# A decoder's first token stage: its drain reordered, the next stage's query projections and first score product used as filling

**Profile.** How to read it: one execution, slowest core, us unless ns; L and a number is a source line. 1 busy time by engine, 2 the same in 40 slices (tenths; PEclk the granted TensorE clock), 3 DMA queues, 4 the chain that set the end, 5 groups by cost and what they waited for, 6 DMA issues and landing times.

```text
span 1006.8 us, 14178 instructions
## 1 busy us (share of the span) xinstructions
PE 967.9 (96%) x4820; PEld 611.4 (61%) x4820; DVE 609.8 (61%) x1747; ACT 532.0 (53%) x1336; POOL 212.7 (21%) x376
## 2 busy tenths in 40 slices
PE   6899999999999999999999999999997799989997
PEld 3444454544444444545776777777775476867885
DVE  1556555466555555556336888888887434556775
ACT  1455555565655555566454666676764433345552
POOL 0400000000000000002133434343432201126664
PEclk9999999999999999999999999999999999999998
DMA  8210001101011100002211012101010140111100
GB/s 317 122 38 21 17 21 27 37 21 38 21 37 46 57 19 22 22 21 75 77 52 53 17 37 74 54 21 54 1 48 17 29 128 27 43 35 38 44 23 32
DMA packets 25307, 47.40 MB, mean 47 GB/s; under 512 B 2301, under 2 KB 15764, under 8 KB 24340
## 3 DMA queue, kind: packets, MB, share of 16 engines
q1 hardware_dynamic: 25236, 46.50, 13.8%
HBM read 31.80 MB, written 14.68 MB: 46 GB/s over the span
## 4 chain that ended last, share of the span: by engine, by line
PE 92%; DVE 4%; ACT 2%; POOL 1%; issue 1%; DMA 1%; POOLq 0%; SPq 0%; DVEq 0%; ACTq 0%
PE a_ps_o L679 13%; PE a_ps_p L624 12%; PE a_ps_s L646 10%; PE t_ps_c L1372 6%; PE a_ps_p L631 6%; PE t_ps_w L1352 6%; PE t_ps_a L226 5%; PE t_ps_o L1958 3%; PE t_ps_s L1940 3%; PE a_ps_p L664 3%; PE a_ps_o L952 3%; PE a_ps_s L931 3%; PE t_ps_f L1975 2%; PE t_ps_w L1360 2%; PE t_ps_x L1427 1%; PE t_ps_c L1409 1%
## 5 line engine op out<-in xcount | busy, mean ns | idle before, releaser
L748 ACT ACTIVATE a_probs<-a_probs,a_negmax 128x1024 f32<-128x1024 f32 (+7 forms) x256 | 195.2, 763 | 176.3 <-DVE a_negmax L796 176.3
L796 DVE CUSTOM_DVE_ANT_0 a_probs<-a_ps_s,a_hide 128x1024 f32<-128x1024 f32 (+3 forms) x128 | 130.8, 1022 | 61.1 <-PE a_ps_s L646 61.0
L679 PE MATMUL a_ps_o<-a_probs,a_v_s 128*64 128x512 f32 (+3 forms) x768 | 138.0, 494 | 1.4 <-DVE a_v_s L808 1.2
L624 PE MATMUL a_ps_p<-a_xt,a_w 128*128 128x512 f32 x256 | 125.8, 626 | 11.7 <-DMA a_xt<-in_xt 8.0
L646 PE MATMUL a_ps_s<-a_q_t,a_k_t 64*128 64x512 f32 (+3 forms) x512 | 107.1, 535 | 0.0
L679 PEld LDWEIGHTS a_ps_o<-a_probs,a_v_s 128*64 128x64 f32 x768 | 48.4, 136 | 83.6 <-issue 66.6
L624 PEld LDWEIGHTS a_ps_p<-a_xt,a_w 128*128 128x128 f32 x256 | 46.1, 195 | 73.1 <-issue 58.3
L786 DVE TENSOR_TENSOR a_v<-a_ps_p,a_bv 128x512 f32<-128x512 f32 x32 | 22.1, 692 | 86.9 <-PE a_ps_p L631 86.9
L1352 PE MATMUL t_ps_w<-k_wk,t_nt 128*128 128x390 f32 (+1 forms) x192 | 70.6, 517 | 1.4 <-ACT t_nt L1496 1.4
L631 PEld LDWEIGHTS a_ps_p<-a_w,a_xt 128*128 128x128 f32 x512 | 60.8, 192 | 17.0 <-issue 15.8
L1508 ACT ACTIVATE t_pr<-t_ps_w,t_mx 128x78 f32<-128x78 f32 x256 | 60.2, 334 | 17.5 <-DVE t_mx L1620 17.3
(11 more groups left out here) (223 smaller groups left out, 1628.3 us busy)
## 6 DMA issues: line engine op xcount, KB each, us to landing
d_heads<-a_out SPq DMA_DIRECT2D x16, 512.0 KB, 3.0
t_heads<-d_heads SPq DMA_DIRECT2D x8, 1024.0 KB, 5.4
a_w<-in_a_w SPq DMA_DIRECT2D x8, 384.0 KB, 3.9
x_wkv<-in_w_t SPq DMA_DIRECT2D x2, 1024.0 KB, 12.6
t_xb<-in_x SPq DMA_DIRECT2D x8, 256.0 KB, 5.6
d_x<-t_x SPq DMA_DIRECT2D x4, 512.0 KB, 6.9
a_xb<-d_x SPq DMA_DIRECT2D x2, 1024.0 KB, 8.4
d_x<-a_x SPq DMA_DIRECT2D x16, 128.0 KB, 1.7
```

What stands on the lines that cost most here:

```text
L624: mm = pe.matmul(ps_p[:, at], w[:, hp % 2, which, e, :], xt[:, e, b * S + half * HALF:b * S + (half + 1) * HALF], start=e == 0, stop=e == ...
L679: mm = pe.matmul(ps_o[rows, lo:hi], v_s[:, j % PB, rows], probs[:, j % PB, h, lo:hi], start=j == 0, stop=last)
L748: nc.scalar.activation(probs[:, j % PB, h, kt * P:S], probs[:, j % PB, h, kt * P:S], ACT.Exp, bias=negmax[:, m % 2, j, h:h + 1], scale=-1. ...
L796: nc.vector.tensor_tensor_reduce(probs[:, j % PB, h, q0:S], held, hide[:, 0:S - q0], -1.0, 3.4e38, ALU.add, ALU.min, negmax[:, m % 2, j, h ...
```

**Timings so far.**

| what | value |
|---|---|
| time, median of 3 (lowest, highest) | 1009.46 us (1008.29, 1010.76) |
| profiled execution: its own time, its span | 1008.58 us, 1006.8 us |
| TensorE matmul (PE) busy | 967.9 us, 96% of the span |
| VectorE (DVE) busy | 609.8 us, 61% |
| ScalarE (ACT) busy | 532.0 us, 53% |
| GpSimd (POOL) busy | 212.7 us, 21% |
| chain of work that ended last, by engine | PE 92%, DVE 4%, ACT 2%, POOL 1% |
| granted TensorE clock, whole span | 0.992 |

**Task.**

```python
def _layernorm(x, axis=-1, eps=1e-05):
    m = jnp.mean(x, axis=axis, keepdims=True)
    v = jnp.var(x, axis=axis, keepdims=True)
    return (x - m) / jnp.sqrt(v + eps)
...
def _quant_act(x):
    scale = 127.0 / jnp.clip(jnp.max(jnp.abs(x), axis=-1, keepdims=True), EPS, None)
    xq = jnp.clip(jnp.round(x * scale), -128.0, 127.0) / scale
...
def _bitlinear(x, w):
    return jnp.einsum('bsi,oi->bso', _quant_act(x), _quant_weight(w))
h = jax.nn.gelu(_bitlinear(x, w1), approximate=False)
return _bitlinear(h, w2)
...
def _L1_attn_ref(y_all, Wq, bq, Wk, bk, Wv, bv, Wo, bo):
    q = (y_all @ Wq + bq) / jnp.sqrt(jnp.asarray(dk, y_all.dtype))
    k = y_all @ Wk + bk
    v = y_all @ Wv + bv
    scores = jnp.einsum('bid,bjd->bij', q, k)
    scores = jnp.where(causal, scores, -jnp.inf)
    weights = jax.nn.softmax(scores, axis=-1)
    ctx = jnp.einsum('bij,bjd->bid', weights, v)
    return ctx @ Wo + bo
...
x = _layernorm(x + _L0_attn_ref(...))     # x is (2, 1024, 256)
x = _layernorm(x + _L0_xattn_ref(...))
x = _layernorm(x + _L0_ffn_ref(...))
x = _layernorm(x + _L1_attn_ref(...))
x = _layernorm(x + _L1_xattn_ref(...))
x = _layernorm(x + _L1_ffn_ref(...))
```

**Modification.** TensorE's order in the drain is rewritten, and with it the order on ScalarE and VectorE. The first query projection moves into the last turn, behind the score products of tile 15. The first score product of the next stage is issued in two halves of 512 columns at two places. The last tile's hidden products go to banks of their own (`hidden_at`), so that they no longer wait for tile 14's hidden values to be turned. The projections land on other banks. VectorE takes the first masked maximum ahead of tile 14's last residual, and ScalarE the first exponential ahead of tile 14's values. GpSimd waits for the last norm of the stage (`normed[X3N]`) before it clears the two operands.

```diff
     def room(self, j):
-        if j < 2:
-            return self.ps_s[:, 1, j * self.HALF:(j + 1) * self.HALF]
-        if j < self.NPART:
-            return self.ps_s[:, 0, (j - 2) * self.HALF:(j - 1) * self.HALF]
-        return self.ps_t[:, self.HALF:S]
+        if j >= self.NPART:
+            return self.ps_t[:, self.HALF:S]
+        row, half = ((1, 1), (0, 1), (1, 1), (1, 0))[j]
+        return self.ps_s[:, row, half * self.HALF:(half + 1) * self.HALF]
...
-    def score(self, pe, n):
+    def score(self, pe, n, piece=None):
...
         if n == 0:
+            pe.wait_ge(self.q_out, 2)
+        elif n == 1:
             pe.wait_ge(self.q_out, self.NPART)
...
         for lo, hi in self.spans(width):
+            if piece is not None and lo != piece * self.HALF:
+                continue
...
-        mm.then_inc(self.scores, 1)
+            if hi == width:
+                mm.then_inc(self.scores, 1)
...
+        def hidden_at(n):
+            return ps_h[:] if n < NT - 1 else nxt.ps_s[:, 1, :].rearrange("p (a n) -> p a n", a=2)
...
             def turn_x2(n, t):
-                if n >= 2:
+                if n == NT - 1:
+                    pe.wait_ge(xqt_out, n)
+                elif n >= 2:
                     pe.wait_ge(vw_out, n - 1)
...
             def hidden(n, t):
                 pe.wait_ge(xqt_out, n + 1)
-                if n > 0:
+                if 0 < n < NT - 1:
                     pe.wait_ge(hqt_out, n)
...
-                        mm = pe.matmul(ps_h[:, half, :], xqt[:, t % 2, e, :], keep.w1q[:, e, half * 512:(half + 1) * 512],
+                        mm = pe.matmul(hidden_at(n)[:, half, :], xqt[:, t % 2, e, :], keep.w1q[:, e, half * 512:(half + 1) * 512],
...
                 pe.wait_ge(normed[X3N], n + 1)
-                pe.wait_ge(xqt_out, min(n + 2, NT))
-                if n == NT - 1:
+                pe.wait_ge(xqt_out, n + 2 if n < NT - 3 else NT)
+                if n >= NT - 2:
                     pe.wait_ge(vw_out, n)
...
             def turn(at, u):                      # TensorE
                 at(turn_hidden, FORWARD)
                 at(scores, SCORE)
+                if u == NT:
+                    pe.wait_ge(xnt_out, NT)
+                    nxt.project(pe, 0)
...
             turns(turn)                           # TensorE
+            last(turn_hidden, 13)
             last(weigh, 15)
-            last(turn_hidden, 13)
-            pe.wait_ge(pt_out, NT * NW)
-            pe.wait_ge(xnt_out, NT)
-            nxt.project(pe, 0)
+            last(feed_forward, 13)
             last(turn_x2, 14)
-            last(feed_forward, 13)
+            nxt.project(pe, 1)
             last(hidden, 14)
+            pe.wait_ge(normed[CN], NT)
+            nxt.score(pe, 0, 0)
+            last(turn_x2, 15)
             last(turn_x3, 13)
-            nxt.project(pe, 1)
+            last(hidden, 15)
             last(values, 13)
-            pe.wait_ge(normed[CN], NT)
+            nxt.score(pe, 0, 1)
+            last(turn_hidden, 14)
+            pe.wait_ge(gelu, NT)
             nxt.project(pe, 2)
-            last(turn_hidden, 14)
+            last(feed_forward, 14)
+            pe.wait_ge(hqt_out, NT - 1)
+            last(turn_hidden, 15)
             nxt.project(pe, 3)
-            last(turn_x2, 15)
-            last(hidden, 15)
-            last(feed_forward, 14)
-            nxt.score(pe, 0)
             last(turn_x3, 14)
+            last(feed_forward, 15)
             last(values, 14)
-            last(turn_hidden, 15)
-            last(feed_forward, 15)
             nxt.score(pe, 1)
             last(turn_x3, 15)
             last(values, 15)
...
             def turn(at, u):                      # ScalarE
                 at(turned_x2, HIDDEN)
                 at(hidden_values, HIDDEN)
+                if u == NT:
+                    nxt.take_q(act, 0)
...
             last(turned_hidden, 13)               # ScalarE
             last(turned_x2, 14)
-            nxt.take_q(act, 0)
+            nxt.take_q(act, 1)
             last(hidden_values, 14)
+            last(turned_x2, 15)
             last(turned_x3, 13)
-            nxt.take_q(act, 1)
+            last(hidden_values, 15)
             last(values_out, 13)
+            last(turned_hidden, 14)
             nxt.take_q(act, 2)
-            last(turned_hidden, 14)
+            last(turned_hidden, 15)
             nxt.take_q(act, 3)
-            last(turned_x2, 15)
-            last(hidden_values, 15)
             last(turned_x3, 14)
+            nxt.exponential(act, 0)
             last(values_out, 14)
-            last(turned_hidden, 15)
-            nxt.exponential(act, 0)
             last(turned_x3, 15)
             last(values_out, 15)
             nxt.exponential(act, 1)
...
             last(x2_of, 15)                       # VectorE
+            last(quantise_x2, 15)
+            last(x3_of, 13)
             last(hidden_max, 14)
-            last(x3_of, 13)
             last(round_hidden, 14)
             last(quantise_hidden, 14)
-            last(quantise_x2, 15)
-            last(residual_3, 14)
             last(hidden_max, 15)
-            last(x3_of, 14)
             last(round_hidden, 15)
             last(quantise_hidden, 15)
             nxt.masked(dve, 0)
+            last(residual_3, 14)
+            last(x3_of, 14)
             last(residual_3, 15)
             last(x3_of, 15)
             nxt.masked(dve, 1)
...
             pool.wait_ge(o_s, NT)                 # GpSimd
+            pool.wait_ge(normed[X3N], NT)
             folding.clear_operands()
```

More of the change, by code:

```diff
@@ L1513, in hidden_values @@
                 act.wait_ge(h_s, n + 1)
-                nc.scalar.activation(hid[:, t % 2, :], ps_h[:].rearrange("p a n -> p (a n)"), ACT.Gelu,
+                nc.scalar.activation(hid[:, t % 2, :], hidden_at(n).rearrange("p a n -> p (a n)"), ACT.Gelu,
                                      scale=xs[:, 4, t:t + 1]).then_inc(gelu, 1)
```

**Estimate beforehand.** TensorE, 96% busy and 92% of the chain, was taken to bound the kernel, so only its idle time could be won: 1.6 + 1.6 + 1.4 + 3.1 - 1.0 = 6.7 us, giving 1002.7 us, range 1000.2 to 1005.6.

**After the run.** New time over old: 0.9882, so faster.

The changed kernel takes 997.82 us (median of 6 runs, 994.83 to 1000.4) against 1010.11 us (median of 6, 1008.29 to 1012.8) for the kernel before. The ratio is 0.9882, with a 95% interval of 0.9863 to 0.9901, so the gain is 10.0 to 13.8 us, about 12.3 in the middle. The forecast was 1002.7 us, with a range of 1000.2 to 1005.6: faster, but too little.

What follows compares the result with a forecast made beforehand.

Steps and rivals of the forecast that it cites:

- The projection in the last turn wins 1.6 us: Last turn: the first projection, moved in, fills TensorE's waits of 0.62, 0.69 and 1.08 us; about 1.6 us won.
- The 2.78 us wait for tile 13's norm gives 1.6 us: TensorE's wait for tile 13's third norm: half a score product, a projection and tile 15's steps win about 1.6 us.
- The two waits for ScalarE's copies, 0.84 and 1.10 us, give 1.4 us: Further on, TensorE's waits for copies by ScalarE get a projection in front of them: 1.4 us won.
- Tile 15's norm is freed by holding the clearing back, 3.1 us: TensorE's largest wait, 3.13 us: with GpSimd's clearing held back, tile 15's third norm ends some 3.5 us sooner; 3.1 us won.
- Tile 14's residual behind the first masked maximum makes a new wait of 1.0 us: Tile 14's residual now comes behind the first masked maximum (1.22 us): a new wait of about 1.0 us, counted against.
- The clearing then costs the second masked maximum nothing that matters: Clearing meets the second masked maximum, whose result TensorE needs only after a turning and a whole score product: nothing counted.

**Why the prediction was right in most of its mechanisms and wrong in its size.**

**The main cause.** The gain is idle time of TensorE in the drain. Its waits there came to about 11.7 us before (0.62 + 0.69 + 1.08 + 2.78 + 0.84 + 0.46 + 1.10 + 3.13 + 0.46 + 0.51) and to 3.57 us after (1.05 + 0.61 + 0.55 + 0.39 + 0.46 + 0.51). The way from tile 15's scores to the next stage's first turning (a transposition on TensorE) fell from 53.46 to 44.74 us, by 8.72. To that comes a fall of TensorE's clock to half, which followed the longest wait before and is gone after: 1.45 us. Among the six kernels profiled (before, after and four variants) it came in just the two in which tile 15's norm was held up by the clearing. Together these make 10.2 us by the traces, inside the measured 10.0 to 13.8. The forecast was a gain of 6.7 us.

**Where the 10.2 us come from.** Two parts, each tried alone. With only GpSimd's clearing held back until the last norm is done, the kernel before went from 1009.14 to 1005.79 us: its trace shows the drain 3.36 us shorter and no fall of the clock behind it. That adds up to 4.8 us, more than the 3.4 us of the medians, and the execution traced was the fastest of eight. With the new order but the clearing as early as before, it took 1002.75 us: the drain was 6.21 us shorter, and the clock fell as before. So the order is the larger part. The wait of GpSimd adds 2.51 us in the drain on top of it, plus the clock's 1.49. Of the order's moves two were taken back alone, the projection in the last turn and the halved score product; the new banks and the orders of VectorE and ScalarE were not tried by themselves.

**The sum, term by term.** It said 1.6 + 1.6 + 1.4 + 3.1 - 1.0 = 6.7 us.

- *The projection in the last turn wins 1.6 us.* Right. From the end of tile 15's scores to the turning of its probabilities it was 4.61 us before (755.22 to 759.83) and 4.62 us after (757.70 to 762.32), with the projection's 1.72 us more in it. (The row of 1.88 us that was read for it is the second projection's; the first took 1.94 before. Ends overlap, so from start to start such a projection takes about 1.72.) With this projection alone put back into the drain the kernel took 999.9 us; its drain was 2.42 us longer, 1.47 of it a fall of the clock in that execution, so about 0.95 is the place.
- *The 2.78 us wait for tile 13's norm gives 1.6 us.* Right: 0.61 + 0.55 us remained, so 1.62. The half score product in front is what does it: with the product issued whole, at the later place, the kernel took 1001.36 us and its drain was 1.72 us longer.
- *The two waits for ScalarE's copies, 0.84 and 1.10 us, give 1.4 us.* Too small. Both went, 1.94 us, and one of two waits of 0.46 us for tile turnings went as well, which the sum had left out. (The 0.55 us above is a wait for the copy that the 0.84 us had waited for, now in front of another instruction. Over both terms it is 3.56 us, where the sum had 3.0.)
- *Tile 15's norm is freed by holding the clearing back, 3.1 us.* Right in mechanism, and in size for the old order: 3.95 us with the clearing beside it, 0.41 without, in both orders. In the new order the hold-up makes TensorE wait 2.27 us in place of 3.13.
- *Tile 14's residual behind the first masked maximum makes a new wait of 1.0 us.* Wrong in size and reason. The new wait is 0.39 us, and the masked maximum doesn't cause it: it ended at 787.91, when the feed-forward product that the residual also needs ended too (787.92). With the score product issued whole, VectorE stood idle for 1.77 us between the maximum and the residual, until that product came, and the wait of TensorE was the same 0.39 us.
- *The clearing then costs the second masked maximum nothing that matters.* Right: it took 1.09 us during the clearing and 1.07 without.

With the measured sizes the drain's terms give 1.72 + 1.62 + 1.94 + 0.46 + 3.13 - 0.39 = 8.5 us, where the traces show 8.72 from start to start; the sum had 6.7.

**The step that failed.** Two things. First, the sum counted idle time and put what idle time does to the clock at nothing. Before, the eight turnings that open the next stage took 1.94 us and the score product behind them 3.36; after, 1.06 and 2.75, at a granted clock of 1.00 in place of 0.50. From the first of these turnings to the next group of them it was 4.94 us before and 3.49 after: 1.45 us which no wait shows. It was legible before the change, since the seven turnings of that next group took 0.93 us. Second, the sum was about 1.8 us too low in its own terms: the masked maximum was charged 1.0 us that it doesn't cost (0.39 us came from elsewhere), the two copies were put 0.5 us too low, and a wait of 0.46 us was left out. By the traces the forecast fell 3.5 us short.

**What the traces leave.** The medians differ by 12.3 us, the traces by 10.2. The mean granted clock of each whole run says something of the difference. The two runs of the changed kernel with a mean clock of 0.993 took 999.6 and 1000.4 us, and the three runs of the kernel before with 0.993 took 1008.62, 1008.76 and 1009.17 (in the session of the variants): at an equal mean clock some 8.9 us, close to the 8.72 of idle time. The rest goes along with the clock, whose mean is 0.995 over the six runs of the changed kernel and 0.992 over the eleven of the kernel before. The traces place 1.45 us of that behind the drain. Whether the change or chance brought the other 2 us isn't shown; the profiled execution of the changed kernel was its slowest, with the lowest clock. Two places where the clock varies lie outside what was changed. By the start of tile 15's scores the six profiled executions lie between 749.43 and 753.29 us, the changed kernel's last, which is why its span is only 8.2 us shorter. And the last matmuls of the kernel run at half clock from an earlier or a later point: from a score product at the same place of the next stage to the end it was 162.09 us before and 161.58 after, and between 161.36 and 162.11 in the others.

**What to carry to other kernels.**

Before pricing a reordering, list every wait of the bounding engine with what ends it, and put next to each filling the moment that the other engine's chain sets: a filling is worth what it covers of that wait, and the half score product here was worth its full 1.72 us. Then read the granted clock behind the longest wait; removing the wait may give back slow matmuls too, here 1.45 us behind a wait of 3.13. Before charging a wait to an instruction that was moved, look whether its successor has another input that comes just as late: here it had, and the charge was wrong. And look for an instruction that takes many times what its twins take: if another engine's instruction ends with it, one wait that moves the other one away can win a good part of what a whole new order does (here 3.4 us beside 6.4 in the medians).

**What the runs showed of the hardware.**

- **A clearing on GpSimd holds up a norm on VectorE for as long as it runs.** The norm (float32, from and to SBUF, 128x256) took 3.95 us next to two clearings of 1.12 and 2.83 us, in two kernels, and 0.41 us elsewhere. It was not let in between the two clearings. The Trainium skill, "SBUF — State Buffer", section "Who interferes with whom", says that VectorE and GpSimd share a pair of ports as an exclusive lock and that VectorE's instructions of this kind can take it; the trace agrees. The same section says that a VectorE instruction with at most one input in SBUF, outside the two-port modes, is left alone; the masked maximum, with one input in PSUM and one in SBUF, agrees with its 1.09 us during the clearing.
- **The same kind of hold-up stands near the kernel's start, and the clock falls behind it.** In the kernel before, VectorE's line is

```profile
29.77 2.80 DVE L437 CAST k_ident_b<-k_ident 128x128 bf16<-128x128 f32 x1
```

  and GpSimd's

```profile
27.98 4.52 POOL L135 TENSOR_TENSOR x_wq_t<-x_wq_t,x_gain 128x2048 f32<-128x2048 f32 x1 [16.68 <-DMA x_wq_t<-in_wq_t]
```

  Both end within 0.1 us of each other, and TensorE's next item is

```profile
32.93 5.11 PE L624 MATMUL a_ps_p<-a_xt,a_w 128*128 128x512 f32 x8 [3.38 <-DVE a_negmax L796]
```

  These eight matmuls took 3.67, 5.10, 5.11, 5.37, 5.37 and 6.70 us in the six profiled executions. In the first of these the granted clock stayed at 1.00, in the others it fell to half for a while. The item behind them starts at 36.62 to 40.33 us, a spread of 3.71, and tile 15's scores, 713 us later, still have a spread of 3.86: nearly all of the scatter between these executions stands by then. The cast ends within 0.1 us of GpSimd's instruction in all six and takes 2.42 to 3.35 us, so that it is held up is well supported, though none ran without it. No run here moved that cast, so what it would give is open.
- **Short waits can bring the clock down as well.** Behind waits of 0.62, 0.92 and 1.08 us in a row it fell in one execution and cost 1.47 us; behind 0.62, 0.91 and 1.08 us (the clearing alone held back) and 0.62, 0.69 and 1.08 us (the kernel before) it did not. The three are the same waits: where 0.9 us stands, the trace lists three of four matmuls, and the missing one fills 0.2 us of it.
